# Summing the squares of keys and values on ScalarE's accumulator instead of on VectorE

**Profiler page.** One profiled execution on the slowest core, in us unless ns is written; L12 is line 12 of the kernel. 1 busy time (PEld: TensorE's weight loads), 2 busy tenths in 40 slices (PEclk: granted clock), 3 DMA queues, 4 the chain that ended last, 5 costly groups with the idle time before them and its releaser, 6 DMA issues. The chain is left out here.

```text
span 3222.3 us, 54447 instructions
## 1 busy us (share of the span) xinstructions
PE 2600.2 (81%) x16782; PEld 1835.7 (57%) x16782; DVE 2000.9 (62%) x4822; ACT 1306.1 (41%) x2213; POOL 170.0 (5%) x160
## 2 busy tenths in 40 slices
PE   0776455575868888887679999999899999976997
PEld 0343333342335445443348888888688888864665
DVE  8998999899989889899912222222122222246555
ACT  0443222265647677666832222222122222235666
POOL 0000000000000000000000000000011111124000
PEclk9988778797989999999979999999899999988999
DMA  5000000024213233233334444444544444411000
GB/s 164 0 1 0 1 0 0 11 81 158 85 72 128 97 118 131 87 128 114 115 120 142 145 152 142 146 151 136 192 136 139 133 137 136 136 38 37 20 26 28
DMA packets 153846, 304.75 MB, mean 95 GB/s; under 512 B 28963, under 2 KB 125476, under 8 KB 153700
## 3 DMA queue, kind: packets, MB, share of 16 engines
q1 hardware_dynamic: 101796, 217.44, 21.4%
q10 hardware_dynamic: 51776, 85.24, 7.3%
q0 software_dynamic: 128, 0.26, 0.0%
HBM read 196.54 MB, written 106.37 MB: 94 GB/s over the span
## 5 line engine op out<-in xcount | busy, mean ns | idle before, releaser
L1088 PE MATMUL banks<-outer,ring 128*128 128x257 f16 x2450 | 544.0, 274 | 15.4 <-DMA outer<-table,heavy 8.4
L1088 PE MATMUL banks<-tabs,ring 128*128 128x257 f16 x2450 | 542.3, 274 | 8.5 <-DMA ring<-counts 8.5
L1089 PE MATMUL banks<-outer,ring 128*128 128x256 f16 x2450 | 543.8, 273 | 0.0
L1089 PE MATMUL banks<-tabs,ring 128*128 128x256 f16 x2450 | 542.2, 273 | 0.0
L744 ACT ACTIVATE ring<-banks 128x512 f16<-128x512 f32 x637 | 382.5, 600 | 378.1 <-POOLq L605 376.2
L1057 PE MATMUL banks<-ring 128*128 128x512 f16 x1102 | 340.3, 421 | 135.6 <-SPq L504 60.9
L745 ACT ACTIVATE banks<-banks 128x512 f32<-128x512 f32 x637 | 384.1, 603 | 0.0
L1664 DVE TENSOR_SCALAR ring<-val,outer 128x512 f16<-128x512 f16 x1102 | 316.0, 345 | 21.5 <-PE banks L1057 21.4
L1057 PEld LDWEIGHTS banks<-ring 128*128 128x128 f16 x1102 | 153.1, 147 | 295.8 <-issue 255.3
L1088 PEld LDWEIGHTS banks<-outer,ring 128*128 128x128 f16 x2450 | 238.7, 97 | 48.8 <-DMA outer<-table,heavy 8.6
L1057 PE MATMUL banks<-outer,ring 128*128 128x512 f16 x549 | 195.6, 423 | 84.2 <-DVE big L1664 50.5
(11 more groups left out here) (340 smaller groups left out, 3442.6 us busy)
## 6 DMA issues: line engine op xcount, KB each, us to landing
ring<-counts SPq DMA_DIRECT2D x98, 800.0 KB, 4.7
counts<-ring ACTq DMA_DIRECT2D x84, 896.0 KB, 3.9
ring<-counts SPq DMA_DIRECT2D x98, 768.0 KB, 4.1
tabs<-in_fw SPq DMA_DIRECT2D x4, 2048.0 KB, 9.8
outer<-in_x SPq DMA_DIRECT2D x5, 1280.0 KB, 13.4
outer<-in_x SPq DMA_DIRECT2D x25, 256.0 KB, 2.8
residual<-outer SPq DMA_DIRECT2D x25, 256.0 KB, 2.2
table<-tabs SPq DMA_DIRECT2D x25, 256.0 KB, 2.5
```

The lines of the kernel that those rows point to most:

```text
L1088: mm(o[:, 0:D + 1], a, xtab[l][:, cb, D:2 * D + 1], start=cb == 0, stop=False)
L1089: m = mm(o[:, 0:D], a, xtab[l][:, cb, 0:D], start=False, stop=cb == NT - 1)
```

**Starting point.**

- median of three timed executions: 3220.04 us
- the profiled execution: 3224.08 us
- its span in the trace: 3222.3 us
- VectorE busy over the span: 2000.9 us (62%)
- ScalarE busy over the span: 1306.1 us (41%)
- TensorE busy over the span: 2600.2 us (81%)

**Reference program.**

```
qkv  = xn @ w_qkv.T                     # 8 heads of 64 for q, k and v
k, v = instance_norm(k), instance_norm(v)   # over the 64 elements of each head
dots = k.T @ v   (per head, over all nodes)
out  = q @ dots / N                     # then @ w_out.T + b_out
instance_norm(t) = (t - mean(t)) * rsqrt(mean((t - mean(t)) ** 2) + 1e-5)
```

**Change tried.** VectorE's reduction of the squares goes. ScalarE squares each head apart, 16 activations of 64 columns for a tile, each with an accumulator output that writes the sum over its 64 columns to one column of `msc` (the tile `mix_small`). Only the last of the 16 signals `s_kvq`. VectorE waits for the last tile of the window, and goes on with the division.

```diff
                 act.wait_ge(s_kvc, t + 1)
-                act.activation(kv_sq[t % 4], kv[t % 4], ACT.Square).then_inc(s_kvq, 1)
+
+                w = window_of(t)
+                k = windows_before(w) % 2 * 120 + (t - WSTART[w]) * 16
+                for g in range(2 * HEADS):
+                    ins = act.activation(kv_sq[t % 4][:, g * DH:(g + 1) * DH], kv[t % 4][:, g * DH:(g + 1) * DH], ACT.Square,
+                                         accum_out=msc[:, k + g:k + g + 1])
+                ins.then_inc(s_kvq, 1)
...
                 b = n % 2 * 120
-                for t in range(WSTART[w], WSTART[w + 1]):
-                    dve.wait_ge(s_kvq, t + 1)
-                    k = b + (t - WSTART[w]) * 16
-                    ins = dve.tensor_reduce(msc[:, k:k + 16], kv_sq[t % 4].rearrange("p (g e) -> p g e", e=DH), axis=AX.X, op=ALU.add)
-                link(ins)
+                dve.wait_ge(s_kvq, WSTART[w + 1])
                 link(dve.tensor_scalar(msc[:, b:b + 2 * c], msc[:, b:b + 2 * c], 1.0 / DH, EPS, op0=ALU.mult, op1=ALU.add))
```

**Estimate beforehand.** VectorE was taken to bound the row stages and exchange rounds; 15.2 + 1.5 - 4.2 - 3.1 = 9.4 us off the profiled 3224.08 gave 3214.7, in proportion 3211 us. Range 3190 to 3262, the forecast case's own 3194 to 3214.

**Outcome.** Change in run time: -0.57%.

The changed kernel takes 3200.45 us (median of 4 runs, 3199.87 to 3204.59) against 3220.1 us: ratio 0.9943, 95% interval 0.9928 to 0.9958. That is 19.7 us faster by the medians, and 0.57% by the ratio. The forecast was 3211, with the right sign and half the size.

What follows compares the result with a forecast made beforehand.

Steps and rivals of the forecast that it cites:

- ScalarE's loop replaces VectorE in the row windows: Eleven row windows: ScalarE's loop of 14.84 us against 14.46, VectorE idle some 2.8 us, 4.2 us lost over eleven.
- The rounds' gain: Exchange rounds: 2.5 us gained in each of six three-tile rounds, 15.2 in all, plus 1.5 in two two-tile rounds.
- The price of one head: ScalarE's squares: c, one head's start to the next's, 0.29 us with a second small instruction for the sum; 4.64 a tile.
- the working's own formula: Row windows, root to root: ScalarE's loop is 10.2 + 16c until c = 0.35, beyond that 4.6 + 32c.
- the term of the row windows: Eleven row windows from root to root: 4.2 us lost, as VectorE's new wait for ScalarE exceeds its gain.
- the rival of a later TensorE: Row windows: later second tiles turn 9.4 us gained into 4 lost, about 3224; part of no change, chance 0.18.
- The first window: First row window, where VectorE waits already: L1336 at 103.41 instead of 100.27 us, 3.1 us lost.
- The read doesn't wait for its activation's end: Rival, ScalarE's heads: the read waits for the squares, c = 0.38, 18 us slower, 3238; chance 0.35 with worse cases.
- It isn't free either: Rival, ScalarE's heads: the accumulator comes free, c = 0.17, 3187 us; chance 0.07.

Runs made afterwards that it cites:

- Rows only: Against the kernel before, only the 24 tiles of the row windows summed on ScalarE, the rounds as before: 3218.82 us, ratio 0.9997.
- the two single tiles: Against the kernel before, rounds on ScalarE plus one tile of each row window: first tile 3191.43 us, second tile 3202.5 us.
- the moved normalisations: Row windows' three normalisations put behind the first tile's heads instead of ahead of the first copies: 3185.91 us from the kernel after, 3219.49 from the kernel before.
- rounds-only kernel: Against the kernel before, only the 26 tiles of the exchange rounds summed on ScalarE, the row windows as before: 3201.04 us, ratio 0.9943.

**Why the prediction was right, and where its size was off.**

- **ScalarE's loop replaces VectorE in the row windows: right.** VectorE's step has 2.17 us of idle time ahead of it in the window shown, where 2.8 were forecast. Rows only, the two single tiles and the moved normalisations show the loop, with its covered part and its bare part.
- **The rounds' gain: right.** 15.2 + 1.5 = 16.7 us were forecast and 17.6 found; a three-tile round gains the 2.5 us that were worked out, with the 0.93 us of waiting for the transposes (0.96 forecast). The six such rounds gave 14.9 of the 17.6 us and the two rounds with two tiles 1.6, close to the 15.2 and 1.5 forecast; the other 1.1 lie in rounds for which nothing was forecast, 0.65 in one without tiles and 0.54 in one with a single tile, and why isn't shown. The rounds-only kernel gave 18.3 us in the timed runs.
- **The price of one head: the mechanism right, the term too large.** Two overlapping instructions were forecast, 0.17 + 0.12 = 0.29 us; they take 0.146 + 0.093 = 0.24. The small square root's 0.13 us to its successor, scaled by columns, overstated both. (By its own rows the working's column costs 0.82 ns, not 0.83, which changes nothing.) At 0.24 the working's own formula gives a loop of 10.2 + 3.8 = 14.0 us, 5 us gained in eleven, where 4.2 lost were forecast; found were 1.7 gained. So the term of the row windows came out with the other sign, and it is 5.9 of the 10.3 us between the gain forecast, 9.4, and the 19.7 found. The first window has 1.0 of them and the rounds 0.9; the other 2.5 can't be told from scatter.
- **The loop at that price: a little short.** It measured 14.30, not 14.0. In two of the eleven windows the roots are 15.47 us apart. In one of them ScalarE's timeline after has the second tile's copies 8.18 us behind the first's, where the working took 6.81:

```profile
146.44 1.05 ACT L669 ACTIVATE tabs<-banks 128x512 f32<-128x512 f32 x2
...
154.62 1.09 ACT L669 ACTIVATE tabs<-banks 128x512 f32<-128x512 f32 x2 [3.04 <-PE banks L896]
```

  The granted clock differs there. The busy times between the two tiles' copies, in the window shown further up and in this one:

```profile
132.56:139.16 6.60, 5.22 (x10) 2.41 (x11) 6.53 (x7) 5.14 (x36) 0.00 (x0) 0.74 0.00 0
146.44:154.62 8.18, 6.80 (x10) 2.88 (x11) 8.04 (x9) 5.15 (x36) 0.00 (x0) 0.58 0.00 1
```

  The same ten matmuls take TensorE 5.22 us at a granted clock of 0.74 and 6.80 at 0.58. That was the rival of a later TensorE, seen in the earlier trace rows; here it comes in two windows, at about 1.4 us each, and not in all.
- **The first window: 3.1 us lost were forecast, 2.08 found.** At 0.24 a head the working gives 1.6. The 0.5 us beyond that can't be put down to the heads: in the rounds-only kernel, whose first window is as before, the first root stands at 101.29 us, 0.6 later than in the earlier trace rows.
- **The rivals.** The read doesn't wait for its activation's end: it starts 0.14 to 0.15 us into the activation's 0.25. It isn't free either: without it the kernel is 18.6 us faster. The page "VectorE: DVE Perf Modes" of the Trainium skill has, in "Two Vector instructions with no wait between them", the operation with an accumulator output as two instructions for VectorE; the groups after show the same for ScalarE, 800 and 800.

**What to carry to other kernels.**

An engine's free time counts where the new work falls: here ScalarE was half idle, and yet the second tile's heads fell on the one stretch between two engines' steps that had 0.6 us to spare, while the first tile's fell into a wait and cost nothing. Before work is moved, follow the loop from one engine's signal back to itself through every engine, and put the work (or move something else) into the wait on it. Sixteen squares with their sums cost ScalarE 3.8 us in place of its one square of 1.05 and VectorE's one reduction of 1.2, so such a move pays only where those microseconds are covered.

**What was not expected of the hardware.**

- Back to back, the read of the accumulator lasts 198 ns in the profile and costs 93 ns; its activation of 64 columns lasts 252 ns and costs 146.
- The kernels with shorter row windows had a higher mean granted clock over them: 0.94 with the reads taken out (100 to 236 us) and with the normalisations moved (100 to 244), 0.88 with the first tile alone on ScalarE (100 to 248), 0.86 in the kernels before and after (100 to 260). The runs don't show why.
- The granted clock stands in the loop between the engines: at 1.00, 0.75 and 0.58 the second tile's copies followed the first's by 5.12, 6.81 and 8.18 us.
